# Expert slots of 256 rows (71 of them) in place of slots of 512 rows (39) in an attention and mixture-of-experts kernel

### Which function is being tuned?

```python
x = x + attention(layernorm(x))            # 16 heads of 8, causal, linear position bias
x = x + ffn(layernorm(x))

# ffn: E = 8 experts, each row goes to its K = 2 best ones; F = 512
xn = x * rsqrt(mean(x * x) + eps) * ln_w
logits = xn @ Wg + bg
vals, idx = top_k(logits, 2);  topk_w = softmax(vals)
for each expert e:
    a = xf @ W1a_e + b1a_e                 # 128 -> 512
    b = xf @ W1b_e + b1b_e                 # 128 -> 512
    y = silu(a) * b @ W2_e + b2_e          # 512 -> 128
    out += w_e[:, None] * y                # w_e is 0 where the row did not choose e
```

### What does the change do?

`CHUNK` becomes 256. All buffers of a slot, and every operation on a slot's rows, take 256 rows (`CT` = 2 tiles of 128) in place of 512. There are 16384 / 256 + 7 = 71 slots. What a slot does once whatever its size (the split of the weights, the copy of the bias, the numbers loaded) is done 71 times. PSUM tiles keep their bank of 512 columns and use 256 of them. The final read-back stays at 512 rows. The tables of slots are longer, the filler regions half as long.

```diff
-    CHUNK = 4 * P
+    CT = 2
+    CHUNK = CT * P
 
     SLOT_TILES = 2 * TILES * P // CHUNK + E - 1
...
-            xg = sbb("xg", [P, 2, 4, ROW], fp32)
-            result_next = sbb("result_next", [P, 2, 4], u32)
-            result_now = sbb("result_now", [P, 2, 4], u32)
+            xg = sbb("xg", [P, 2, CT, ROW], fp32)
+            result_next = sbb("result_next", [P, 2, CT], u32)
+            result_now = sbb("result_now", [P, 2, CT], u32)
             xhl = sbb("xhl", [P, 2, 2, CHUNK], fp32r)
             sa = sbb("sa", [P, 2, CHUNK], fp32)
             hT = sbb("hT", [P, 2, FC, CHUNK], fp32)
-            ys = sbb("ys", [P, 2, 4, D], fp32)
+            ys = sbb("ys", [P, 2, CT, D], fp32)
...
-            ab_ps = [[psb(f"ab_ps{i}{j}", [P, CHUNK]) for j in range(2)] for i in range(2)]
+            ab_ps = [[psb(f"ab_ps{i}{j}", [P, 512]) for j in range(2)] for i in range(2)]
...
-                        for t in range(4):
+                        for t in range(CT):
                             nc.gpsimd.indirect_dma_start(
...
-                            nc.scalar.activation(sa[:, c % 2, :], ab_ps[c % 2][0][:, :], ACT.Silu,
+                            nc.scalar.activation(sa[:, c % 2, :], ab_ps[c % 2][0][:, 0:CHUNK], ACT.Silu,
...
-                            nc.scalar.copy(xhl[:, 1 - s, 0, :], xt_ps[:, :]).then_inc(xhi_ready, 1)
+                            nc.scalar.copy(xhl[:, 1 - s, 0, :], xt_ps[:, 0:CHUNK]).then_inc(xhi_ready, 1)
...
-                        stt(hT[:, s, c, :], ab_ps[c % 2][1][:, :], bias_now[:, s, FC + c:FC + c + 1], sa[:, c % 2, :],
+                        stt(hT[:, s, c, :], ab_ps[c % 2][1][:, 0:CHUNK], bias_now[:, s, FC + c:FC + c + 1], sa[:, c % 2, :],
                             ALU.add, ALU.mult).then_inc(h_ready, 1)
...
-                        tt(xhl[:, o, 1, :], xt_ps[:, :], xhl[:, o, 0, :].bitcast(fp32), ALU.subtract).then_inc(xhl_ready, 1)
+                        tt(xhl[:, o, 1, :], xt_ps[:, 0:CHUNK], xhl[:, o, 0, :].bitcast(fp32), ALU.subtract).then_inc(xhl_ready, 1)
...
-                        tt(ys[:, o, :, :], y_psb[o][:, :].rearrange("p (t d) -> p t d", d=D),
-                           b2[:, bass.ds(e[0] * D, D)].unsqueeze(1).to_broadcast([P, 4, D]), ALU.add).then_inc(y_ready, 1)
+                        tt(ys[:, o, :, :], y_psb[o][:, 0:CHUNK].rearrange("p (t d) -> p t d", d=D),
+                           b2[:, bass.ds(e[0] * D, D)].unsqueeze(1).to_broadcast([P, CT, D]), ALU.add).then_inc(y_ready, 1)
...
-                                last_i = nc.tensor.matmul(ab_ps[c % 2][ab][:, :], w1_now[:, s, wpart, ab, c * P:(c + 1) * P],
+                                last_i = nc.tensor.matmul(ab_ps[c % 2][ab][:, 0:CHUNK], w1_now[:, s, wpart, ab, c * P:(c + 1) * P],
                                                           xhl[:, s, xpart, :], start=m == 0, stop=m == 2)
...
-                        for t in range(4):
+                        for t in range(CT):
                             last_i = nc.tensor.transpose(xt_ps[:, t * P:(t + 1) * P], xg[:, o, t, 0:D], ident)
...
-                        for t in range(4):
+                        for t in range(CT):
                             for c in range(FC):
                                 last_i = nc.tensor.matmul(y_psb[o][:, t * D:(t + 1) * D], hT[:, o, c, t * P:(t + 1) * P],
...
-    route = np.concatenate([np.tile(E - np.arange(E), (P, 1)), np.tile(17 * 512 * np.arange(E), (P, 1)),
-                            np.tile(np.arange(2 * TILES // 4 + E + 2) - 1.0, (P, 1))],
+    route = np.concatenate([np.tile(E - np.arange(E), (P, 1)), np.tile(33 * 256 * np.arange(E), (P, 1)),
+                            np.tile(np.arange(2 * TILES // 2 + E + 2) - 1.0, (P, 1))],
                            1).astype(np.float32)
```

More of the change, by code:

```diff
@@ L1004, in build_program @@
             hT = sbb("hT", [P, 2, FC, CHUNK], fp32)
-            ys = sbb("ys", [P, 2, 4, D], fp32)
+            ys = sbb("ys", [P, 2, CT, D], fp32)
             yg = sbb("yg", [P, 4, 2, QT, D], fp32)
-            ab_ps = [[psb(f"ab_ps{i}{j}", [P, CHUNK]) for j in range(2)] for i in range(2)]
+            ab_ps = [[psb(f"ab_ps{i}{j}", [P, 512]) for j in range(2)] for i in range(2)]
             y_psb = [psb(f"y_psb{i}", [P, 512]) for i in range(2)]
-            xt_ps = psb("xt_ps", [P, CHUNK])
+            xt_ps = psb("xt_ps", [P, 512])
             w_split = sem("w_split")
@@ L1088, in _ @@
                 load(SLOT_TILES // 2, 0)
-                sp.wait_ge(y_scattered[0], 64 * ((SLOT_TILES + 1) // 2))
-                sp.wait_ge(y_scattered[1], 64 * (SLOT_TILES // 2))
+                sp.wait_ge(y_scattered[0], 16 * CT * ((SLOT_TILES + 1) // 2))
+                sp.wait_ge(y_scattered[1], 16 * CT * (SLOT_TILES // 2))
                 def load_results(q, m):
                     for choice in range(2):
-                        rows = ys_dram[bass.ds(choice * TILES * P + q * CHUNK, CHUNK), :].rearrange("(t p) d -> p t d", p=P)
+                        rows = ys_dram[bass.ds(choice * TILES * P + q * QT * P, QT * P), :].rearrange("(t p) d -> p t d", p=P)
                         sp.dma_start(yg[:, m, choice, :, :], rows).then_inc(y_loaded[m], 16)
@@ L1202, in iteration @@
                         dve.wait_ge(next_taken, j)
-                        wait(dve, y_scattered[o], 64 * (k if s else k - 1))
+                        wait(dve, y_scattered[o], 16 * CT * (k if s else k - 1))
                         nc.vector.tensor_copy(result_now[:, o, :], result_next[:, o, :]).then_inc(next_moved, 1)
@@ L1327, in layout_constants @@
                           const_q.reshape(P, -1), const_k.reshape(P, -1)], 1).astype(bf16)
-    route = np.concatenate([np.tile(E - np.arange(E), (P, 1)), np.tile(17 * 512 * np.arange(E), (P, 1)),
-                            np.tile(np.arange(2 * TILES // 4 + E + 2) - 1.0, (P, 1))],
+    route = np.concatenate([np.tile(E - np.arange(E), (P, 1)), np.tile(33 * 256 * np.arange(E), (P, 1)),
+                            np.tile(np.arange(2 * TILES // 2 + E + 2) - 1.0, (P, 1))],
                            1).astype(np.float32)
     route16 = np.concatenate([q[:, None] < q[None, :], np.ones((P, P))], 1).astype(bf16)
-    empty = np.zeros((15 * 512, P + 4), np.uint32)
-    empty[:, P] = 2 * TILES * P + np.arange(15 * 512)
+    empty = np.zeros((15 * 256, P + 4), np.uint32)
+    empty[:, P] = 2 * TILES * P + np.arange(15 * 256)
     result_rows = (np.arange(2)[None, None, :] * TILES * P + np.arange(TILES)[None, :, None] * P
```

### What does the profiler show before the change?

The page is one execution under the profiler, slowest core; times in us unless marked ns, Lnnn a source line. Parts: engine busy times, 40 slices in busy tenths (PEclk is TensorE's granted clock), DMA queues, the critical chain, the costliest instruction groups (busy, mean ns, idle before and its releaser), DMA issues. The chain is left out here.

```text
span 1242.7 us, 27388 instructions
## 1 busy us (share of the span) xinstructions
PE 1092.6 (88%) x7876; PEld 775.5 (62%) x7877; DVE 929.9 (75%) x2357; ACT 556.6 (45%) x1054; POOL 528.1 (42%) x724
## 2 busy tenths in 40 slices
PE   4899999999999999999999996179999999999930
PEld 2566655655655655655655654068888888888820
DVE  5888889889889989989989985346556565665537
ACT  1355544544544544544544543044444444444424
POOL 4333254454454454454454453513344334434420
PEclk8899999999999999999999998579999999999975
DMA  9200000000000000000000000342111121121149
GB/s 277 106 3 3 3 20 7 15 19 3 17 19 3 17 19 3 17 19 3 17 19 3 18 21 20 104 136 61 54 54 56 54 60 56 56 60 51 38 125 302
DMA packets 63608, 60.18 MB, mean 48 GB/s; under 512 B 7536, under 2 KB 54256, under 8 KB 63280
## 3 DMA queue, kind: packets, MB, share of 16 engines
q1 hardware_dynamic: 54480, 40.80, 11.2%
q0 software_dynamic: 9088, 18.89, 4.5%
HBM read 35.54 MB, written 27.12 MB: 50 GB/s over the span
## 5 line engine op out<-in xcount | busy, mean ns | idle before, releaser
L372 POOL TENSOR_SCALAR qm<-qs 32x512 fp32r<-32x512 f32 x256 | 160.7, 628 | 233.7 <-DVE qs L537 181.4
L1122 POOL DMA_INDIRECT expert_outputs<-ys,result_now x156 | 149.3, 957 | 246.6 <-DVE ys L1224 209.0
L560 DVE TENSOR_REDUCE negmax<-s 128x2 f32<-128x512 f32 (+1 forms) x384 | 245.3, 680 | 7.1 <-issue 2.9
L1259 PE MATMUL ab_ps<-xhl,w_now 128*128 128x512 f32 x936 | 236.1, 402 | 3.3 <-DVE w_now L1218 2.7
L1195 DVE SCALAR_TENSOR_TENSOR hT<-ab_ps,bias_now,sa 128x512 f32<-128x512 f32 x156 | 116.9, 750 | 105.2 <-ACT sa L1150 67.3
L1259 PEld LDWEIGHTS ab_ps<-xhl,w_now 128*128 128x128 f32 x936 | 171.5, 190 | 37.0 <-DVE w_now L1218 4.1
L1150 ACT ACTIVATE sa<-ab_ps,bias_now 128x512 f32<-128x512 f32 x156 | 107.5, 689 | 192.5 <-PE ab_ps L1259 189.2
L489 ACT ACTIVATE pk<-s 128x512 f32<-128x512 f32 x256 | 139.5, 600 | 42.4 <-PE s L833 42.3
L1280 PEld LDWEIGHTS y_psb<-w,hT 128*128 128x128 f32 x1248 | 145.3, 192 | 4.4 <-issue 1.4
L1280 PE MATMUL y_psb<-w,hT 128*128 x1248 | 145.7, 275 | 1.0 <-DVE hT L1195 1.0
L407 POOL DMA_INDIRECT expert_inputs<-xrows,slot_now x112 | 109.7, 979 | 45.8 <-issue 34.2
(11 more groups left out here) (146 smaller groups left out, 1928.0 us busy)
## 6 DMA issues: line engine op xcount, KB each, us to landing
xg<-expert_inputs SPq DMA_DIRECT2D x39, 264.0 KB, 2.9
yg<-expert_outputs SPq DMA_DIRECT2D x32, 256.0 KB, 4.4
w<-in_dram SPq DMA_DIRECT2D x3, 2048.0 KB, 14.3
qm<-maxT SPq DMA_DIRECT2D x256, 4.0 KB
out_dram<-xs SPq DMA_DIRECT2D x16, 256.0 KB, 4.3
expert_outputs<-ys,result_now POOLq DMA_INDIRECT x156, 2.2
expert_inputs<-in_dram SPq DMA_DIRECT2D x8, 264.0 KB, 4.9
expert_inputs<-in_dram SPq DMA_DIRECT2D x1, 1848.0 KB, 15.5
```

The lines of the kernel that those rows point to most:

```text
L372: last = nc.gpsimd.tensor_scalar(qm[buf][32 * head:32 * head + 32, 2 * h:2 * h + 2, head, :], qs[32 * head:32 * head + 32, 2 * h:2 * h + 2 ...
L560: reduce(dst, src, AX.X, ALU.max, negate=True).then_inc(max_ready, 1)
L1122: nc.gpsimd.indirect_dma_start(ys_dram, bass.IndirectOffsetOnAxis(result_now[:, 1 - s, t:t + 1], 0), ys[:, 1 - s, t, :], None).then_inc(y_ ...
L1259: last_i = nc.tensor.matmul(ab_ps[c % 2][ab][:, :], w1_now[:, s, wpart, ab, c * P:(c + 1) * P], xhl[:, s, xpart, :], start=m == 0, stop=m ...
```

### How long did it take before?

| | |
|---|---|
| median of 3 runs | 1242.94 us (1242.72 to 1243.03) |
| span of the profiled execution | 1242.7 us |
| PE busy | 1092.6 us (88%) |
| DVE busy | 929.9 us (75%) |
| ACT busy | 556.6 us (45%) |
| POOL busy | 528.1 us (42%) |
| first-layer matmuls (L1259) | 936, 236.1 us busy |
| second-layer matmuls (L1280) | 1248, 145.7 us busy |

### What was predicted before the run?

The chain through ScalarE and VectorE, not TensorE, was to bound slots: 401 us against 371, 30 us more, less about 5 for the last slot, plus about 1 for tables: 26 us slower at most; 1265 us taken, range 1236 to 1292.

### What happened to the run time?

Slower: a run takes 2.2% more time than it did.

| | before | after |
|---|---|---|
| median | 1242.99 us (4 runs) | 1270.37 us (1268.34 to 1272.06, 4 runs) |
| ratio to before | | 1.0218 (95%: 1.0206 to 1.0231) |
| slots | 39 | 71 |
| PE busy | 1092.6 us | 1081.5 us |

The account below looks back on a forecast made before the run.

Parts of the forecast that it names:

- Its slots came to 401 us: Expert stage: 71 slots, with 11.3 us for each pair, were to take 401 us, 30 us more than 371.
- some handovers might overlap: Handovers in a slot's chain: some may overlap, so 1265 us was taken instead of the full 26 us slower.
- a net 4 us: Ends of the expert stage: shorter last slot gives back about 5 us, longer slot tables cost about 1 us.
- 26 us slower at most: Whole kernel: the sum of the slots, the shorter last slot and the longer tables, as an upper limit.
- TensorE is no longer the limit; the chain second Silu, weights, split, bias, third product is.: Expert stage, 256-row slot: the chain through ScalarE and VectorE takes 5.4 us, more than TensorE's 4.75 us.
- That chain makes a plain slot 5.4 us.: Slot pieces: 1.6 us to second Silu, then 0.45, weights 1.25, split 1.2, bias 0.35, third product 0.55.
- Behind a turn of the loop the late first product pushes the split back about 0.5 us, so a pair takes 11.3 us.: Slot after each loop turn: split about 0.5 us later; two slots 11.3 us, 71 slots 401 us.
- VectorE stands idle at the turn.: Each loop turn, every second slot: VectorE idles about 1.95 us before its first product.
- TensorE's own turn, which the forecast put at nothing: TensorE at a loop turn: the forecast's sum has no term for it.
- TensorE's work as half of 9.50 us: TensorE in a 256-row slot: 4.75 us; 71 slots would be 337 us against 371 us, 34 us less.
- The opposite case of the forecast: Expert stage: VectorE's waits overlap, TensorE stays the limit at 4.8 us a slot, about 1208 us; chance of faster 0.14.
- The shorter last slot gives back 5 us, the longer tables cost 1 us.: Last slot: half its output matmuls and scatters, about 5 us back; longer slot tables, about 1 us more.

### Why was the prediction right, and where its steps missed?

The prediction said 1265 us; measured were 1270.4 us, 27.4 us above the 1243.0 us of before. The main cause: work of fixed size in each slot (above all the split of the first-layer weights, 1.16 us on ScalarE and then 1.27 us on VectorE) and in each turn of the loop. It stands ahead of VectorE's product for the third of the four hidden blocks, for which TensorE's next slot waits. It fitted under TensorE's 9.52 us a slot when a slot had 512 rows and no longer fits under its 5.06 us. TensorE now stands idle 0.66 us a slot on average (23.0 us in 35 slots), 47 us in 71 slots, where from 860 to 1160 us it never waited before. With the weight split cut to 8 columns the ratio to before fell from 1.0218 to 1.0040 (22 us), with the slots written out and no turns to 1.0059 (20 us), and with both to 0.9948 (34 us). The two overlap: a turn makes the first product late, and what that costs is the split standing behind it. With the split cut, a slot with a late first product took 5.20 us, no more than its neighbours. The same two edits at 512 rows gave 1.0002 and 1.0012, nothing.

The sum as measured, for the slots: half of the old slot would be 4.76 us, and 71 x 4.76 - 371 = -33 us, because fewer filler rows are computed. TensorE's dearer small matmuls: 71 x (5.06 - 4.76) = +21 us. Waits: 71 x 0.66 = +47 us. Together +35 us; an earlier start (2.2 us) and a shorter last slot with its scatters (5.6 us) gave back about 8 us.

That the forecast came within 5 us of this is in part luck. Its slots came to 401 us, and 406 us were measured; it took off 4 us because some handovers might overlap, of which the measured pieces show nothing; and the edges gave back 8 us where it had a net 4 us. Its "26 us slower at most" did not hold: 27.4 us were measured.

Step by step:

- "TensorE is no longer the limit; the chain second Silu, weights, split, bias, third product is." Right. In the slot shown the third product ended at 1014.34 us and TensorE's next slot started at 1014.39 us. With the output bias put behind the third product the kernel took 1262.3 us (ratio 1.0149), and with a PSUM bank for each hidden block, so that TensorE no longer had to wait for that product, 1260.5 us (1.0126).
- "That chain makes a plain slot 5.4 us." Measured 5.30 us (1014.39 to 1019.69). Each piece was right to 0.1 us: 1.58 us to the second Silu, 0.38 to the weights, 1.27 to the split, 1.20 to the bias, 0.34 to the third product, 0.53 to TensorE's next matmuls. Together they are the whole slot.
- "Behind a turn of the loop the late first product pushes the split back about 0.5 us, so a pair takes 11.3 us." The split moved back 0.57 us (3.80 against 3.23 us into the slot) and the slot from 5.30 to about 5.84 us. A pair took 11.43 us.
- "VectorE stands idle at the turn." Only half of the late start is VectorE's: in the slot behind a turn the Silu on ScalarE came 0.6 us later than in a plain one (1.26 against 0.66 us into the slot), and VectorE another 0.6 us after that.
- Missed: TensorE's own turn, which the forecast put at nothing. At every second turn, so after one slot of four (5.88 us), its next matmuls started about 0.6 us later than the third product allowed. That slot stayed when the split was cut away, when the other engines' turns were made rarer and when PSUM had a bank for each hidden block, and was gone in the kernel without turns. 71 / 4 x 0.58 = 10 us. The other slots being up to 0.1 us shorter than forecast hid half of it, so that 401 us became 406 us and not 411 us.
- Missed, without effect on the sum: TensorE's work as half of 9.50 us. It measured 5.06 us; six 256-column matmuls take 0.79 us (1009.48 to 1010.27) where six of 512 columns took 1.47 us (855.80 to 857.27). The opposite case of the forecast, TensorE as the limit at 4.8 us a slot and 1208 us, was therefore out of reach: with turns and split both gone a slot still took 5.19 us and the kernel 1236.4 us.
- "The shorter last slot gives back 5 us, the longer tables cost 1 us." The tail was 5.6 us shorter. The start came 2.2 us earlier in place of 1 us later, and what made it so was not looked into.

My first reading behind the result, that the split alone made the waits, fell: cutting it was to give 1222 us and gave 1248.8 us. Rarer turns were to help by 8 to 15 us. They cost 7 us with turns of four slots on all engines but TensorE, and 15 us with such turns on all engines. Each turn then held its engine longer: where TensorE kept its two slots the first product came 3.40 us into the slot, with two slots to a turn 2.46 us, with no turn ahead 1.27 us. With the turns of four slots on TensorE too, it paused 1.86 us at each, and behind ten of sixteen such pauses its granted clock stood at 0.50 for about 3 us, which made the slot there about 8 us in place of 6.9 us.

What inside a turn takes the time is not settled. The Trainium skill, "Runtime: NRT & Kernel Launch", Instruction fetch mechanics, states that a taken branch to a target outside the two pages of instructions at hand must fetch the page first. The traces show no such fetch at a turn: the two instruction queues moved 19 and 20 packets in the whole kernel with its 34 turns, 20 and 21 with 17 turns of four slots, and 44 and 43 with the slots written out on four engines, where there is more code and no turn. So the pauses are there without transfers in these queues, as far as the profile has them.

Part of a turn's price is likely the load of the experts' numbers. With the slots written out and three numbers loaded for each, the first product came 1.60 us into the slot in place of 1.27 us, without any turn. A turn of two slots loads four numbers and one of four slots six, so a longer load can be what makes the longer turn dearer, and no run holds the one fixed while it changes the other. Nor does any show why each engine's turn takes 0.6 us more at every second one: in the kernel after ScalarE stood idle 1.93 us at one turn and 1.34 us at the next, VectorE 2.52 and 1.90 us, TensorE 0.83 and 0.20 us.

### What carries over to other kernels?

Before halving a tile, list what does not halve: operations per tile of fixed size, loads and the jump of the loop, handovers between engines. Put them one behind the other from the first wait to the one that frees the limiting engine, and compare that with the engine's own time at the new size; here 9.52 us hid all of it and 5.06 us did not. Work that is free at one tile size (split cut at 512 rows: ratio 1.0002) can be worth 2% at half the size.

A turn of a loop costs what the work around it can't hide: with 512 rows writing the slots out gave nothing (ratio 1.0012). Its price must be measured with the body at hand: fewer turns of four slots made this kernel slower (ratio 1.0338 against 1.0218, part of it by the clock), no turns made it faster (1.0059).

### What did the runs show of the hardware that I had not expected?

- A turn with four slots and six numbers loaded costs more than one with two slots and four numbers. Time from a slot's first matmul to its first product: 2.46 us behind a turn of two slots, 3.40 us behind one of four (TensorE at two). TensorE paused 1.86 us at a turn with four slots on all engines. Behind ten of sixteen such pauses its granted clock then stood at 0.50 for about 3 us (1043 to 1046 us for one), behind the other six at 1.00.
- TensorE's pause fell at every second turn of two slots, with the same instructions in each (slots of 5.30 and 5.88 us by turns), and ScalarE and VectorE took 0.6 us more at the same turns. The Trainium skill, "Advanced Engine Details and Errata", Control Flow Timing, gives about 108 ns for a compare and branch; what a turn as a whole costs here is several times that, 0.6 us on ScalarE alone, with the loads of the experts' numbers in it.
- fp32r matmuls of 256 columns take 0.132 us each back to back (0.79 us for six), those of 512 columns 0.245 us (1.47 us for six): half the columns, 54% of the time, at a granted clock of 1.00 in both. In a run of 18 those of 512 columns took 0.232 us each (851.26 to 855.44 us, 4.18 us).
